# Turning two columns of maxima with one matmul onto two partitions, and casting them into the row in two parts

### Which function is being tuned?

```python
# layer 0, per image; xf is (128, 1024)
phi, theta, g = w_phi @ xf + b_phi, w_theta @ xf + b_theta, w_g @ xf + b_g     # 64 rows each
attn = softmax(theta.T @ phi, axis=-1)                                        # 1024 x 1024
x1 = w_mask @ (attn @ g.T).T + b_mask + xf
# layer 1
q = w1b @ relu(w1a @ x1 + b1a) + b1b                                          # 16 rows
k = w2b @ relu(w2a @ x1 + b2a) + b2b
out = x1 + x1 @ softmax(q.T @ k, axis=-1).T
```

### What does the change do?

The tile of negative maxima gets 64 columns for each chunk, of which the first holds the maxima and the other 63 are zeroed once by GpSimd at the start. One matmul with these 128 columns as the stationary operand puts the first chunk's maxima onto partition 0 and the second chunk's onto partition 64 of the bank, instead of two matmuls that each spread one column over all partitions. ScalarE then casts the two rows of 128 elements with an instruction each, and those who wait for the row wait for both.

```diff
--- before.py
+++ after.py
@@ -159,7 +159,8 @@
         q = sb("q", [P, N], f32r)
         k = sb("k", [P, N], f32r)
         part_max = sb("part_max", [P, 2, CHUNKS, 2])
-        negmax = sb("negmax", [P, 2 * QUARTERS, 2, 2], f32r)
+
+        negmax = sb("negmax", [P, 2 * QUARTERS, 2, 2, CI], f32r)
         probs = {(t, u): sb(f"probs{t}_{u}", [P, 2, QUART]) for t, u in ST}
         rden = sb("rden", [P, QUARTERS, 2])
         shift = sb("shift", [P, QUARTERS, 2, 2])
@@ -200,6 +201,7 @@
         wqk_ready = sem("wqk_ready")
         nat_ready = sem("nat_ready")
         part_max_ready = sem("part_max_ready")
+        negmax_zeroed = sem("negmax_zeroed")
         negmax_ready = sem("negmax_ready")
         negmax_spread = sem("negmax_spread")
         negmax_placed = {(t, h): sem(f"negmax{t}_{h}_placed") for t, h in NEGMAX}
@@ -244,7 +246,7 @@
 
         def placed(t, h):
 
-            return negmax_placed[t, h], 1
+            return negmax_placed[t, h], 2
 
         def max_row(t, h):
             return (theta_max, MAX_ROW_0) if t < QUARTERS else (q, MAX_ROWS_1[h])
@@ -350,10 +352,9 @@
                 ring = spread_ring(t, h)
                 pe.wait_ge(negmax_ready, NEGMAX[t, h] + 1)
                 take((nat_left if t < QUARTERS else post_left)[ring], placed(t, h))
-                for i in range(2):
-                    one = negmax[:, t, h, i:i + 1].bitcast(f32)
-                    last = transpose(spread_bank(t, h)[:, chunk(i)], one.to_broadcast([P, P]), ident[:, :])
-                last.then_inc(negmax_spread, 1)
+
+                both_chunks = negmax[:, t, h, :, :].bitcast(f32).rearrange("p c o -> p (c o)")
+                transpose(spread_bank(t, h)[:, :P], both_chunks, ident[:, :]).then_inc(negmax_spread, 1)
 
             def st_scores(t, u):
                 n = ST[t, u]
@@ -509,7 +510,9 @@
             def place_negmax(t, h):
                 act.wait_ge(negmax_spread, SPREAD.index((t, h)) + 1)
                 operand, r = max_row(t, h)
-                copy(operand[r:r + 1, quart(t)], spread_bank(t, h)[r:r + 1, :QUART]).then_inc(negmax_placed[t, h], 1)
+                for i in range(2):
+                    copy(operand[r:r + 1, chunk(t % QUARTERS * 2 + i)],
+                         spread_bank(t, h)[i * CI:i * CI + 1, :P]).then_inc(negmax_placed[t, h], 1)
                 if h == 1:
                     act.wait_ge(shift_ready, 2 * WEIGHED.index((t, h)) + 2)
                     run(factor[:, t - QUARTERS, :, :], shift[:, t - QUARTERS, :, :], ACT.Exp).then_inc(factor_ready, 1)
@@ -592,11 +595,11 @@
                 c = 2 * q4
                 halves = range(2) if t < QUARTERS or t == WHOLE else [h]
                 dve.wait_ge(part_max_ready, 1 + max(NAT.index((layer, c + i, half_)) for i in range(2) for half_ in halves))
-                vec.reduce_max(negmax[:, t, h, :], part_max[:, layer, c:c + 2, halves[0]:halves[-1] + 1], AX.X,
+                vec.reduce_max(negmax[:, t, h, :, 0], part_max[:, layer, c:c + 2, halves[0]:halves[-1] + 1], AX.X,
                                negate=True).then_inc(negmax_ready, 1)
                 if h == 1:
 
-                    above, below = negmax[:, t, 1, :].bitcast(f32), shift[:, q4, :, :]
+                    above, below = negmax[:, t, 1, :, 0].bitcast(f32), shift[:, q4, :, :]
                     dve.wait_ge(negmax_ready, NEGMAX[t, h] + 1)
                     vec.tensor_scalar(below[:, 0, :], above, 0.0, None, ALU.min).then_inc(shift_ready, 1)
                     vec.scalar_tensor_tensor(below[:, 1, :], above, 0.0, above, ALU.min, ALU.subtract).then_inc(shift_ready, 1)
@@ -676,6 +679,7 @@
             theta_low(0, QUART)
             for n in range(4):
                 maxima(n)
+            dve.wait_ge(negmax_zeroed, 1)
             combine(0, 0)
             phi_low(0)
             phi_low(1)
@@ -703,12 +707,15 @@
             gp.affine_select(out=ident[:, :], in_=ident[:, :], compare_op=ALU.not_equal, fill=1.0, base=0,
                              pattern=[[-1, P]], channel_multiplier=1).then_inc(ident_ready, 1)
 
+            gp.memset(negmax[:, :, :, :, :].bitcast(f32), 0.0).then_inc(negmax_zeroed, 1)
+
             def theta_copied(start, stop):
                 pool.wait_ge(theta_max_ready, start // HALF + 1)
                 gp.tensor_copy(theta[:CI, start:stop], theta_max[:CI, start:stop]).then_inc(theta_hi_ready, 1)
 
 
             pool.wait_ge(ident_ready, 1)
+            pool.wait_ge(negmax_zeroed, 1)
             theta_copied(0, QUART)
             pool.wait_ge(theta_hi_ready, 1)
             gp.memset(g_val[:, :, P:], 1.0).then_inc(ones_ready, 1)
```

### What did one profiled run look like?

One profiled execution on the slowest core, in us unless ns is written; L12 is line 12 of the kernel. 1 busy time (PEld: TensorE's weight loads), 2 busy tenths in 40 slices (PEclk: granted clock), 3 DMA queues, 4 the chain that ended last, 5 costly groups with the idle time before them and its releaser, 6 DMA issues.

```text
span 71.8 us, 1369 instructions; the slowest of 8 cores (70.4 to 71.8 us)
## 1 busy us (share of the span) xinstructions
PE 65.8 (92%) x478; PEld 60.9 (85%) x478; DVE 41.5 (58%) x101; ACT 39.5 (55%) x81; POOL 10.2 (14%) x21
## 2 busy tenths in 40 slices
PE   4999867999999999999999998999998999999940
PEld 4998346999999997999799997997887999999930
DVE  0000899978349638960387068922697769967050
ACT  0800846873633487455945596479936746555400
POOL 7700410079000000000000000000005165100000
PEclk9999999999999999999999999999999999999999
DMA  0772730000000000000000000000000000022202
GB/s 1 133 146 89 283 119 0 0 0 0 0 9 0 0 0 0 0 0 9 0 5 0 0 5 0 0 9 0 0 0 0 0 0 0 0 82 73 73 0 73
DMA packets 1812, 1.99 MB, mean 28 GB/s; under 512 B 205, under 2 KB 1678, under 8 KB 1806
## 3 DMA queue, kind: packets, MB, share of 16 engines
q1 hardware_dynamic: 1584, 1.77, 8.5%
q10 hardware_dynamic: 222, 0.14, 0.8%
HBM read 1.38 MB, written 0.52 MB: 27 GB/s over the span
## 4 chain that ended last, share of the span: by engine, by line
PE 79%; ACT 7%; DVE 7%; issue 2%; DVEq 0%
PE acc L403 33%; PE nat L347 11%; PE st L443 6%; PE st L373 5%; PE st L376 5%; PE st L374 5%; PE post L329 3%; PE post L422 2%; PE acc L311 2%; PE post L355 2%; ACT hid_f L465 2%; ACT hid L465 2%; DVE part_max L587 2%; PE post L403 2%; PE post L414 1%
## 5 line engine op out<-in xcount | busy, mean ns | idle before, releaser
L499 ACT ACTIVATE probs<-st 128x512 f32<-128x512 f32 x32 | 19.1, 596 | 12.4 <-PE st L374 6.3
L587 DVE TENSOR_REDUCE part_max<-nat 128x1 f32<-128x512 f32 x32 | 21.3, 687 | 4.6 <-PE nat L347 4.1
L403 PE MATMUL acc<-g_val,probs 128*128 128x129 f32 x128 | 16.9, 274 | 0.0
L403 PEld LDWEIGHTS acc<-g_val,probs 128*128 128x128 f32 x128 | 15.7, 191 | 0.0
L403 PE MATMUL acc<-v_val,probs 128*128 128x129 f32 x112 | 15.2, 275 | 0.0
L403 PEld LDWEIGHTS acc<-v_val,probs 128*128 128x128 f32 x112 | 13.9, 191 | 0.1
L373 PE MATMUL st<-theta,phi 128*128 128x256 f32 x32 | 9.1, 305 | 0.5 <-ACT theta_max L512 0.5
L734 POOL TENSOR_SCALAR first<-acc_q,factor 128x129 f32<-128x129 f32 x6 | 3.6, 616 | 39.7 <-ACT factor L515 39.7
L374 PE MATMUL st<-theta_max,phi_one 65*128 65x256 f32 x32 | 8.4, 283 | 0.0
L347 PE MATMUL nat<-phi_one,theta_max 65*128 65x512 f32 x16 | 7.0, 465 | 0.9 <-DVE part_max L587 0.7
L376 PE MATMUL st<-q,k 128*128 128x256 f32 x32 | 7.2, 305 | 0.2 <-ACT q L512 0.2
(11 more groups left out here) (69 smaller groups left out, 79.7 us busy)
## 6 DMA issues: line engine op xcount, KB each, us to landing
x_sb<-x_dram SPq DMA_DIRECT2D x4, 128.0 KB, 4.3
xt<-x_turned_dram SPq DMA_DIRECT2D x1, 512.0 KB, 3.2
out_dram<-res SPq DMA_DIRECT2D x3, 128.0 KB, 2.0
w_late<-late_dram SPq DMA_DIRECT2D x1, 192.0 KB, 3.4
out_dram<-res SPq DMA_DIRECT2D x2, 64.0 KB, 1.7
w_first<-w_dram ACTq DMA_DIRECT2D x1, 68.0 KB, 3.0
w_value<-value_dram ACTq DMA_DIRECT2D x1, 65.0 KB
```

The source lines that it names most:

```text
L403: last = mm(sums_of(n, c), probs[t, u][:, i, chunk(c)], value[:, 2 * u + i, :], start=clears, stop=u == units[-1] and i == 1, skip_group_c ...
L499: run(probs[t, u][:, :, :], st[n % 2][:, :].rearrange("p (m n) -> p m n", m=2), ACT.Exp).then_inc(probs_ready, 1)
L587: vec.reduce_max(part_max[:, layer, c, h:h + 1], nat[NAT_RING["nat", n]][:, :], AX.X, negate=False).then_inc(part_max_ready, 1)
```

### What were the times without the change?

| what | value |
|---|---|
| time before, median of 3 | 73.62 us (73.48 to 73.65) |
| the profiled execution's own time | 73.54 us |
| its span, slowest core | 71.8 us (cores 70.4 to 71.8) |
| TensorE busy, matmul | 65.8 us (92%) |
| TensorE busy, weight load | 60.9 us (85%) |
| VectorE busy | 41.5 us (58%) |
| ScalarE busy | 39.5 us (55%) |
| GpSimd busy | 10.2 us (14%) |
| TensorE's share of the chain that ended last | 79% |
| mean granted clock of TensorE, over the cores | 0.998 to 1.000 |

### What did the forecast say?

The prediction took TensorE, busy 92% of the span, to bound the kernel. Gains of 0.55 and 0.06 us less 0.08 us made about 0.5 us off 73.62: 73.15 us forecast, range 72.7 to 73.75.

### What happened to the run time?

Run time went up by 1.2%.

The change made the kernel slower: 74.51 us (median of 4 runs, 74.31 to 76.88) against 73.64 us, ratio 1.0115 with a 95% interval of 1.0089 to 1.0141. That is 0.85 us more, where 0.5 us less was forecast. In some executions of any kernel a core gets a lower clock, as one did in the profiled one (0.955, 76.88 us); the ratios leave these out, and the trace is read on core 0, at a clock of 1.000 and with a span of 72.6 us.

The account below looks back on a forecast made before the run.

Parts of the forecast that it names:

- the cost of the pair of casts: ScalarE's two 128-column casts in each run: a pair should end 0.44 us after its start, against 0.36 us for one cast.
- The rival: ScalarE: casts of one partition don't overlap, 0.18 us more a run, making 74.2 us; slower by over 0.3% got 0.12.
- a cost of 0.08 us at one place on the chain: At 34.9 us the cast stands on the chain behind other ScalarE work, and costs 0.08 us.
- a gain lost at another: The pair of matmuls at 41 us gives almost nothing, since ScalarE's keys end the chain there, their queue 0.08 us longer.
- gains of 0.11 us at five pairs of matmuls: On the chain near 18.1, 45.4, 56.4, 59.1 and 62.3 us, one matmul removed saves 0.11 us each, 0.55 us together.
- the pair near 62.3 us: One of the five pairs of matmuls on the chain where removing one was to save 0.11 us.
- The matmul's gain: In every run one of two matmuls goes, with a weight load; worth 0.11 us where the pair stands on the chain.
- the prediction's own terms: Gains on the chain: 0.11 us at five pairs, and 0.03 us at two (11.9 and 53.5 us) followed by cast waits.
- the spread near 18 us: The pair of matmuls near 18.1 us on the chain, where removing one was to save 0.11 us.
- The memset: GpSimd zeroes 2048 elements a partition from near 3.4 us in about 1.9 us, hidden before its next work at 8.1 us.

### Why was the prediction wrong?

**The main cause.** The two casts of the change read partition 0 and then partition 64 of the bank, and no trace here shows ScalarE overlapping two instructions whose start partition differs. The pair takes 0.52 to 0.54 us in place of one cast of 0.36 us, eleven times, on an engine whose queue releases TensorE's next work at several places. With the two matmuls left as they were and only the row cast in two parts, the kernel took 73.72 us when both parts were read from one partition (ratio 1.0014) and 74.90 us when they were read from partitions 0 and 64 (1.0174). With the whole change but the second cast reading partition 0, it took 73.34 us (0.9962) against 74.5 us (1.0115). The two comparisons put the switch of partitions at 1.18 and 1.13 us.

**The step that failed** is the cost of the pair of casts. The prediction took it as 0.44 us, from two copies of 128 columns that start 0.17 us apart though each takes 0.27 us. Those two copies read from one start partition; the new casts read from two, and take 0.53 us. That the size was right for the case that it fits is shown by the runs that read one partition: 0.41 and 0.42 us for the pair. The profile before already held the warning: the hidden units' first activation covers all 128 partitions and takes 0.47 us, the second reads and writes from partition 64, and it starts 0.50 us after the first, each time. The pair of neighbours to compare with is one that changes its partitions.

**The rival** that the prediction named, that the casts don't overlap and each run costs ScalarE 0.18 us more, is what happened. Its reason was off: it took casts of one partition not to overlap, and they do (0.42 us a pair) where both read from the same one. Its sum was off too: six times 0.18 us less three times 0.11 us is 0.75 us, so 74.4 us and not the 74.2 us given, with 74.5 us measured. A slower kernel got a chance of 12%.

**Where a longer ScalarE queue costs** was underrated. The prediction saw a cost of 0.08 us at one place on the chain (the cast at 34.9 us), a gain lost at another, and gains of 0.11 us at five pairs of matmuls. Measured on one core of each kernel, the chain lost 0.17 us at that cast, 0.23 us more up to the wait for q at 44 us, and 0.30, 0.27 and 0.18 us near 51, 58 and 63 us. The last of these is where a gain of 0.11 us was counted, at the pair near 62.3 us: the chain now runs through the exponentials and the casts, and no longer through the matmul. At 42 us the exponentials started 0.27 us after the single cast had started before, and 0.56 us after the first of the two casts after. Of the 0.29 us, 0.18 is the longer pair and 0.11 the step to the exponentials: they began 0.09 us before the cast's end, and begin 0.02 us after it now that the last cast reads another partition than they do. At 58 us the cast was done at 57.43 us before (57.07 + 0.36) and TensorE took the weights of the next st matmul at 57.49 us without waiting; after, the casts ended at 58.24 us, and the weights had waited 0.32 us when they were taken at 58.28 us.

**The matmul's gain** was right in mechanism. On the chain the pair of matmuls fell from 0.22 to 0.11 us. With one matmul and one cast of 256 elements alone the kernel took 72.81 us (ratio 0.9890, 0.9852 to 0.9929), 0.8 us less, as much as the prediction's own terms make without the casts (0.11 us at seven pairs, 0.77 us). Beside two casts it gave less: 0.4 us, by the kernels with two casts and two matmuls against those with two casts and one (1.0174 against 1.0115 with the switch of partitions, 1.0014 against 0.9962 with the second cast kept on the first one's partition). The prediction counted it in full wherever it saw no wait. At the spread near 18 us, counted at 0.11 us, only 0.05 us came: the st matmul behind it took 0.19 us on the chain instead of 0.12; its cause wasn't looked into.

**The sum** of the steps from kernel to kernel is +0.10 us for the split (which can't be told from nothing), +1.18 us for the switch of partitions and -0.43 us for the rest of the change, the single matmul with its memset: +0.85 us. The last term is what is left of the measured total, so that the sum comes out proves nothing by itself.

**The memset** of GpSimd was forecast at 1.9 us and hidden. It took 1.81 us, and GpSimd still idled 3.00 us behind it.

**Clock.** TensorE's mean granted clock was 1.000 on core 0 after, and 0.998 to 1.000 over the cores before, so the loss isn't a clock effect.

The Trainium skill, "ScalarE: Activation LUTs", in its section "What ACT_TABLE_LOAD costs", states that back-to-back ACTIVATEs overlap by about 93 ns. The traces agree at most places where the start partitions stay the same: before the change, the exponentials at 42.10 us begin 0.09 us before the end of the cast ahead of them. They differ wherever a start partition changes: there is no overlap, and the next instruction starts 0.02 to 0.03 us after the end. The measurement decides.

### What carries over to other kernels?

When an instruction is split, price the pieces from neighbours in the trace that step between partitions as the pieces will; two pieces of a row cost 0.42 us from one partition and 0.53 us from two. Before work is moved from a saturated engine to one that is half idle, check the places where the busy engine arrives just in time: here 0.11 us a run on TensorE was paid with 0.17 us a run on ScalarE, and the second was the larger on the chain. If both rows are wanted from one matmul, a layout that keeps one start partition for what ScalarE reads and writes one after the other would avoid this cost; no run here built one that also gives the right result.

### What was not expected of the hardware?

- ScalarE overlapped neighbouring instructions, by about 0.1 us, only where the partition at which they start reading, and that at which they start writing, stayed the same. Read partition changed alone: the second of two casts of 0.26 us into one row started 0.28 us after the first, against a pair of 0.42 us without the change. Written partition changed alone: a cast started 0.02 us after the end of the exponentials ahead, against 0.11 us before it where both stayed. On the eight cores after the change, 112 instructions stood behind one that differed in the read partition alone, with no more than 0.03 us between the two, and none overlapped it.
- The same start partitions aren't enough for an overlap. After the change, all 24 activations of the keys that stood straight behind exponentials, both from partition 0, began 0.02 to 0.03 us after their end. Why isn't shown.
- The two instructions need not cover the same number of partitions: before the change, a cast of one partition and exponentials of 128, both from partition 0, overlapped (a start at 42.10 us against an end at 42.19 us).
- A read and a write that start at different partitions are no hindrance by themselves: two casts that both read partition 0 and write row 64 took 0.41 us together, as an overlapping pair does.
